# Softplus remainder and early expert selection move from VectorE to GpSimd in an eight-core selective-scan and expert-layer kernel

**Profile.** The page is one execution under the profiler, slowest core; times in us unless marked ns, Lnnn a source line. Parts: engine busy times, 40 slices in busy tenths (PEclk is TensorE's granted clock), DMA queues, the critical chain, the costliest instruction groups (busy, mean ns, idle before and its releaser), DMA issues.

```text
span 735.8 us, 6661 instructions; the slowest of 8 cores (726.1 to 735.8 us)
## 1 busy us (share of the span) xinstructions
PE 576.8 (78%) x1774; PEld 256.2 (35%) x1774; DVE 617.6 (84%) x885; ACT 477.6 (65%) x846; POOL 530.4 (72%) x256
## 2 busy tenths in 40 slices
PE   8896889789755686797786798787459577899994
PEld 3342334234211131242221252222025353466783
DVE  2496897589898999998999996998998987795646
ACT  3667877889776677777776667655854468431633
POOL 0056777758699889999889997866999879881000
PEclk9998899999977699899699887677658598599897
DMA  4187553058903636464734350515553030000000
GB/s 136 50 270 227 175 173 115 17 188 273 241 0 105 199 107 223 104 215 133 200 111 133 82 190 0 175 57 158 100 140 118 0 116 0 1 0 15 3 13 29
DMA packets 28171, 84.46 MB, mean 115 GB/s; under 512 B 3851, under 2 KB 5397, under 8 KB 22758
## 3 DMA queue, kind: packets, MB, share of 16 engines
q1 hardware_dynamic: 28134, 84.04, 38.3%
HBM read 57.41 MB, written 9.83 MB: 91 GB/s over the span
## 4 chain that ended last, share of the span: by engine, by line
PE 49%; ACT 16%; DVE 15%; issue 10%; POOL 6%; DMA 3%; SPq 1%; DVEq 0%; ACTq 0%; POOLq 0%
DVE h L1366 8%; PE mb L1472 7%; PE mb L1503 6%; PE fb L1514 5%; ACT da L893 5%; PE fb L1503 5%; PE y L1649 4%; DVE u L1340 3%; POOL u L973 3%; POOL p L987 3%; PE mb L1540 2%; DMA dtx_s<-dtx_d 2%; PE y L1472 1%; PE fb L1589 1%; PE fb L1627 1%
## 5 line engine op out<-in xcount | busy, mean ns | idle before, releaser
L1366 DVE TENSOR_TENSOR_SCAN h<-da,state,u 128x512 f32<-128x512 f32 x256 | 311.8, 1263 | 12.3 <-ACT da L893 11.3
L987 POOL TENSOR_TENSOR p<-h,c_rows 128x2048 f32<-128x2048 f32 (+1 forms) x78 | 288.0, 3698 | 45.8 <-DVE h L1366 36.0
L893 ACT ACTIVATE da<-dt_s,a_neg 128x512 f32<-128x512 f32 x384 | 256.2, 686 | 78.4 <-DVE h L1366 70.8
L973 POOL TENSOR_TENSOR u<-dtx_s,b_rows 128x512 f32<-128x512 f32 (+2 forms) x95 | 231.9, 2443 | 36.1 <-DVE h L1354 31.7
L1649 PE MATMUL y<-p,fold 128*32 128x512 f32 x504 | 80.3, 717 | 33.6 <-POOL p L987 33.6
L1354 DVE SCALAR_TENSOR_TENSOR h<-da,u 128x512 f32<-128x512 f32 x128 | 82.6, 683 | 16.1 <-ACT da L893 13.7
L1340 DVE TENSOR_TENSOR u<-b_ps,dtx_s 128x1024 f32<-128x1024 f32 x64 | 89.5, 1399 | 4.3 <-ACT b_ps L802 2.2
L1514 PE MATMUL fb<-x_t,fw 128*128 128x512 f32 x128 | 64.2, 626 | 7.4 <-ACT xi L773 3.3
L1503 PE MATMUL mb<-xi,fw 128*128 128x512 f32 x112 | 51.0, 598 | 6.9 <-ACT xc L775 4.9
L1472 PE MATMUL mb<-zs,ident 128*128 128x512 f32 x48 | 32.8, 772 | 22.2 <-DVE dt_and_rows L1159 11.2
L1503 PE MATMUL fb<-xi,fw 128*128 128x512 f32 x64 | 34.3, 686 | 9.4 <-ACT xi L773 9.4
(11 more groups left out here) (310 smaller groups left out, 855.8 us busy)
## 6 DMA issues: line engine op xcount, KB each, us to landing
dt_s<-dt_d SPq DMA_DIRECT2D x16, 1024.0 KB, 8.2
dtx_s<-dtx_d SPq DMA_DIRECT2D x16, 1024.0 KB, 10.4
dt_s<-p SPq DMA_DIRECT2D x32, 256.5 KB, 3.1
dtx_s<-dt_and_rows SPq DMA_DIRECT2D x32, 256.0 KB, 2.7
b_rows<-bc SPq DMA_DIRECT2D x5, 1024.0 KB, 6.6
dt_d<-dt_and_rows SPq DMA_DIRECT2D x16, 256.0 KB, 2.5
dtx_d<-dt_and_rows SPq DMA_DIRECT2D x16, 256.0 KB, 2.1
c_rows<-bc SPq DMA_DIRECT2D x16, 256.0 KB, 6.2
```

What stands on the lines that cost most here:

```text
L893: nc.scalar.activation(da[s % DA][:, :], src, ACT.Exp, scale=a_neg[:, w.dir, s:s + 1]).then_inc(s_exp, 1)
L973: nc.gpsimd.tensor_tensor(u[:, at + own:at + 4, :], dtx_s[:, i % 2, own:4, :], b_rows[:, w.buf, q:q + 1, :].broadcast_to([P, 4 - own, T]), ...
L987: op = nc.gpsimd.tensor_tensor(p[:, to:to + count, :], h[:, at:at + count, :], c_rows[:, q:q + 1, :].broadcast_to([P, count, T]), ALU.mult)
L1366: nc.vector.tensor_tensor_scan(h[:, s % RING, :], da_s, u_s, state[:, w.dir, s:s + 1], ALU.mult, ALU.add).then_inc(s_scan, 1)
```

**Timings so far.**

- time, median of 3 runs (lowest to highest): 732.45 us (731.72 to 734.8)
- profiled execution: its time, span of its slowest core: 737.65 us, 735.8 us
- spans of the 8 cores: 726.1 to 735.8 us
- busy: VectorE (DVE): 617.6 us, 84%
- busy: TensorE matmuls (PE): 576.8 us, 78%
- busy: GpSimd (POOL): 530.4 us, 72%
- busy: ScalarE (ACT): 477.6 us, 65%

**Task.**

```python
dt = jax.nn.softplus(x_dbl[..., :DT_RANK] @ dt_W.T + dt_b)
def step(h, ins):
    x_t, dt_t, B_t, C_t = ins
    dA = jnp.exp(dt_t[..., None] * A)
    h = dA * h + (dt_t * x_t)[..., None] * B_t[:, None, :]
    y = jnp.einsum('bdn,bn->bd', h, C_t)
    return (h, y)
...
activation = jnp.sqrt(jax.nn.softplus(logits))
top_vals, top_idx = jax.lax.top_k(activation, K)
combine = jnp.sum(jax.nn.one_hot(top_idx, E, dtype=X.dtype) * top_vals[..., None], axis=-2)
...
x = _layernorm(x + _L0_attn_ref(...))
x = _layernorm(x + _L0_ffn_ref(...))
```

**Change tried.** The `d` term of fronts 3, 4 and 5 (12 instructions of 128x512) is computed on GpSimd, at steps 27, 31, 35 and 39 of GpSimd's list, where VectorE had it at 31, 35, 39 and 43. TensorE's `sm` waits for it there. For the two early units the selection (rank below 1.5, times the root) goes from one VectorE instruction `q6` to two on GpSimd, `p6` and `q6`. The `e` part of the early units, which adds epsilon to two variances, becomes two instructions of one column each. The tables of all engines move a number of other parts by one to five steps (a table part is cut where marked).

```diff
@@ -95,50 +95,52 @@
...
-POOL_3 = table((-12, "hs0"), (-6, "hl2"), (-6, "hs1"), (-4, "hl3"), (-2, "hs2"), (-2, "hs3"), (1, "hl0"), (8, "hl1"))
-DVE_3 = table((31, "d0"), (35, "d1"), (36, "dx0"), (39, "d2"), (40, "dx1"), (43, "d3"), (43, "dx2"), (48, "dx3"))
+DVE_3 = table((36, "dx0"), (40, "dx1"), (43, "dx2"), (46, "dx3"))
+POOL_3 = table((-12, "hs0"), (-6, "hl2"), (-6, "hs1"), (-4, "hl3"), (-2, "hs2"), (-2, "hs3"), (1, "hl0"), (8, "hl1"),
+               (27, "d0"), (31, "d1"), (35, "d2"), (39, "d3"))
...
-DVE_FULL = table((31, "d0"), (35, "d1"), (36, "dx0"), (39, "d2"), (40, "dx1"), (43, "d3"), (43, "dx2"), (46, "dx3"))
-POOL_FULL = table((2, "hs0"), (2, "hl2"), (6, "hs1"), (6, "hl3"), (10, "hs2"), (14, "hs3"), (18, "hl0"), (22, "hl1"))
+DVE_FULL = table((36, "dx0"), (40, "dx1"), (43, "dx2"), (46, "dx3"))
+POOL_FULL = table((2, "hs0"), (2, "hl2"), (6, "hs1"), (6, "hl3"), (10, "hs2"), (14, "hs3"), (18, "hl0"), (22, "hl1"),
+                  (27, "d0"), (31, "d1"), (35, "d2"), (39, "d3"))
...
-           (23, "lg"), (23, "lc"), (23, "q1"), (23, "q2"), (23, "q3"), (24, "q4"), (24, "q5"), (32, "q6"), (42, "m0"),
+           (23, "lg"), (23, "lc"), (23, "q1"), (23, "q2"), (23, "q3"), (24, "q4"), (24, "q5"), (42, "m0"), (44, "m1"),
-           (28, "z3"), (28, "k3"))),
+           (28, "z3"), (28, "k3"), (28, "p6"), (28, "q6"))),
...
@@ -946,6 +948,12 @@
                         pool.wait_ge(s_pe, FRONT.pe_at(f, f"c{by}"))
                     pool.wait_ge(s_pool, FRONT.pool_at(f, f"hs{by}"))
                     op = nc.gpsimd.tensor_copy(xi[:, k % 2, 0:TAPS - 1], halo[:, of.dir, k, :])
+                elif kind == "d":
+
+                    pool.wait_ge(s_act, FRONT.act_at(f, f"E{k}"))
+                    if k:
+                        pool.wait_ge(s_pe, FRONT.pe_at(f, f"sm{k - 1}"))
+                    op = nc.gpsimd.tensor_scalar(soft_d(f, k), soft_e(f, k), 1.0, -1.0, ALU.add, ALU.add)
                 else:
 
                     pool.wait_ge(s_act, FRONT.act_at(f, f"X{k}"))
@@ -1033,9 +1041,19 @@
                 elif name == "z3":
                     pool.wait_ge(x.m_pool, x.pool["y3"])
                     op = nc.gpsimd.tensor_tensor(x.root, sq, x.root, ALU.mult)
-                else:
+                elif name == "k3":
                     pool.wait_ge(x.m_pool, x.pool["z3"])
                     op = nc.gpsimd.tensor_tensor(x.root, x.soft, x.root, ALU.mult)
+                elif name == "p6":
+
+                    pool.wait_ge(x.m_dve, x.dve["q5"])
+                    op = nc.gpsimd.tensor_scalar(x.rank, x.rank, 1.5, None, ALU.is_lt)
+                else:
+
+                    pool.wait_ge(x.m_pool, x.pool["p6"])
+                    pool.wait_ge(s_set_pool, 1 + len(early))
+                    op = nc.gpsimd.tensor_tensor(x.comb[:, :, 0:NEXP], x.rank,
+                                                 x.root.rearrange("p (t e) -> p t e", t=2), ALU.mult)
                 op.then_inc(x.m_pool, 1)
 
             def window(w):
@@ -1186,7 +1204,11 @@
                 elif kind == "e":
                     n = int(k) - 1
                     dve.wait_ge(x.m_dve, x.dve[f"v{2 * n + 1}"])
-                    op = nc.vector.tensor_scalar(x.veps[:, n, :], x.mv[:, n, :, 1], EPS, None, ALU.add)
+                    if x.tail:
+                        op = nc.vector.tensor_scalar(x.veps[:, n, :], x.mv[:, n, :, 1], EPS, None, ALU.add)
+                    else:
+                        for t in range(2):
+                            op = nc.vector.tensor_scalar(x.veps[:, n, t:t + 1], x.mv[:, n, t, 1:2], EPS, None, ALU.add)
                 elif kind in "xyz":
 
                     v, y = x.roots[int(k) - 1]
@@ -1279,11 +1301,8 @@
                         op = nc.vector.tensor_reduce(x.rank, x.cmp_gt, AX.X, ALU.add)
                     else:
 
-                        if x.tail:
-                            dve.wait_ge(x.m_dve, x.dve["k3"])
-                        else:
-                            dve.wait_ge(x.m_pool, x.pool["k3"])
-                        dve.wait_ge(s_set_pool, 1 + len(units if x.tail else early))
+                        dve.wait_ge(x.m_dve, x.dve["k3"])
+                        dve.wait_ge(s_set_pool, 1 + len(units))
                         op = nc.vector.scalar_tensor_tensor(x.comb[:, :, 0:NEXP], x.rank, 1.5,
                                                             x.root.rearrange("p (t e) -> p t e", t=2),
                                                             ALU.is_lt, ALU.mult)
@@ -1463,7 +1482,10 @@
                 elif name[:2] == "sm":
 
                     i = int(name[2])
-                    pe.wait_ge(s_dve, FRONT.dve_at(f, f"d{i}"))
+                    if f.at > WARM:
+                        pe.wait_ge(s_pool, FRONT.pool_at(f, f"d{i}"))
+                    else:
+                        pe.wait_ge(s_dve, FRONT.dve_at(f, f"d{i}"))
                     pe.wait_ge(s_act, FRONT.act_at(f, f"L{i}"))
                     if f.at == 0 and i == 2:
                         pe.wait_ge(s_set_dve, SETUP_DVE + 2)
@@ -1589,7 +1611,7 @@
                             mm = nc.tensor.matmul(x.up[g % len(x.up)][:, (e % 2) * UNIT:(e % 2 + 1) * UNIT], w1[:, k, e, :],
                                                   x.x1_t[:, k, :], start=(k == 0), stop=(k == 1))
                 elif name == "ct":
-                    pe.wait_ge(x.m_dve, x.dve["q6"])
+                    pe.wait_ge(*((x.m_dve, x.dve["q6"]) if x.tail else (x.m_pool, x.pool["q6"])))
                     pe.wait_ge(x.m_act, x.act["h8"])
                     pe.wait_ge(s_set_pool, 1 + len(units if x in late else early))
                     for t in range(2):
```

More of the change, by code:

```diff
@@ L97 @@
 DVE_0 = table((0, "c1"), (0, "c3"), (1, "d0"), (1, "g0"), (1, "l0"), (1, "t0"), (1, "ss0"), (1, "dx0"), (2, "d1"),
-              (2, "g1"), (2, "l1"), (2, "t1"), (2, "ss1"), (2, "dx1"), (3, "d2"), (3, "d3"), (69, "ss2"),
-              (69, "dx2"), (76, "ss3"), (76, "dx3"))
+              (2, "g1"), (2, "l1"), (2, "t1"), (2, "ss1"), (2, "dx1"), (3, "d2"), (3, "d3"), (68, "ss2"),
+              (69, "dx2"), (76, "ss3"), (78, "dx3"))
 POOL_0 = table((0, "hs0"), (0, "hl2"), (0, "hs1"), (0, "hl3"), (0, "hs2"), (0, "hs3"), (0, "hl0"), (0, "hl1"))
 PE_1 = table((-55, "x0"), (-51, "x1"), (-50, "c0"), (4, "x2"), (6, "c1"), (6, "x3"), (9, "c2"), (12, "c3"),
-             (23, "xp"), (26, "dt0"), (31, "dt1"), (32, "sm0"), (37, "dt2"), (38, "sm1"), (43, "dt3"), (44, "sm2"),
+             (23, "xp"), (26, "dt0"), (31, "dt1"), (32, "sm0"), (36, "dt2"), (38, "sm1"), (43, "dt3"), (44, "sm2"),
              (50, "sm3"))
@@ L107 @@
               (48, "E3"), (50, "L3"))
[L108 to L112, removed]
+DVE_1 = table((31, "d0"), (36, "ss0"), (37, "d1"), (37, "dx0"), (42, "ss1"), (43, "d2"), (43, "dx1"), (45, "d3"),
+              (47, "ss2"), (49, "dx2"), (54, "ss3"), (55, "dx3"))
@@ L113 @@
+POOL_1 = table((-52, "hs0"), (-52, "hl2"), (-52, "hs1"), (4, "hl3"), (6, "hs2"), (8, "hs3"), (15, "hl0"), (19, "hl1"))
+PE_2 = table((-30, "k0"), (-16, "x0"), (-15, "x1"), (-13, "c0"), (-9, "x2"), (-8, "c1"), (-4, "x3"), (-3, "c2"),
+             (4, "c3"), (8, "k1"), (12, "k2"), (12, "xp"), (16, "dt0"), (20, "z0"), (21, "dt1"), (22, "sm0"),
              (26, "z1"), (27, "dt2"), (28, "sm1"), (30, "z2"), (33, "dt3"), (35, "sm2"), (40, "z3"), (40, "sm3"),
-             (46, "k3"))
-ACT_2 = table((-26, "K0"), (-10, "X0"), (-7, "X1"), (-5, "V0"), (-3, "X2"), (-1, "V1"), (1, "X3"), (5, "V2"),
[1 row of a table removed]
+             (44, "k3"))
@@ L117 @@
+ACT_2 = table((-26, "K0"), (-15, "X0"), (-8, "X1"), (-6, "V0"), (-4, "X2"), (-2, "V1"), (0, "X3"), (4, "V2"),
[1 row of a table added]
               (24, "Z0"), (25, "L0"), (26, "A1"), (26, "R1"), (28, "E1"), (29, "D0"), (30, "Z1"), (31, "L1"),
               (31, "A2"), (32, "R2"), (33, "E2"), (35, "L2"), (35, "D1"), (36, "Z2"), (38, "A3"), (38, "R3"),
[1 row of a table removed]
[1 row of a table added]
 DVE_2 = table((21, "d0"), (27, "d1"), (28, "dx0"), (33, "d2"), (33, "dx1"), (39, "d3"), (41, "dx2"), (46, "dx3"))
-POOL_2 = table((-10, "hs0"), (-7, "hl2"), (-7, "hs1"), (-2, "hs2"), (-2, "hl3"), (2, "hs3"), (3, "hl0"), (7, "hl1"))
+POOL_2 = table((-11, "hs0"), (-8, "hl2"), (-8, "hs1"), (-3, "hs2"), (-3, "hl3"), (1, "hs3"), (2, "hl0"), (6, "hl1"))
@@ L122 @@
 PE_3 = table((-17, "x0"), (-14, "c0"), (-12, "x1"), (-7, "x2"), (-6, "c1"), (-5, "x3"), (-1, "c2"), (-1, "c3"),
-             (18, "xp"), (25, "dt0"), (29, "dt1"), (30, "sm0"), (33, "dt2"), (36, "sm1"), (37, "dt3"), (39, "sm2"),
+             (18, "xp"), (25, "dt0"), (29, "dt1"), (30, "sm0"), (33, "dt2"), (36, "sm1"), (37, "dt3"), (43, "sm2"),
              (44, "z0"), (47, "sm3"), (47, "z1"), (49, "z2"), (52, "z3"))
@@ L134 @@
                 (40, "sm2"), (44, "sm3"), (46, "z0"), (49, "z1"), (51, "z2"), (54, "z3"))
-ACT_FULL = table((0, "X0"), (4, "V0"), (6, "X1"), (7, "V1"), (11, "X2"), (15, "V2"), (17, "X3"), (21, "V3"),
[3 rows of a table removed]
```

(22 more changed lines are left out.)

**Estimate beforehand.** VectorE was taken to set the pace, GpSimd close behind. Of at most 22.6 us removed, 7 us of the remainders' 13.9 and 3 of 8.7 us at the last window were counted: 10 us less, 722.5 us, range 715 to 731 us.

**Effect.** New time over old: 1.0156, so slower.

The changed kernel takes 741.73 us (median of 4 runs, 740.72 to 751.3) where the kernel before takes 732.09 us (median of 4, 729.79 to 734.8): a ratio of 1.0156, 95% interval 1.0112 to 1.0201. It is slower. The kernel before is not the same everywhere: beside the experiments it took 750.13 us on one chip (747.39 to 752.6) and 749.14 us on another (733.97 to 751.35).

The account below looks back on a forecast made before the run.

Parts of the forecast that it names:

- that the work fits into GpSimd's idle time: Three full-front windows: 12 added GpSimd instructions, at most 15.4 us, against 43.9 us idle; only some 14 us idle per window.
- The bound of 1.28 us: GpSimd: time of a two-input instruction over 512 columns, taken as the most each of the 12 added instructions costs.
- that half of 13.9 us comes back on VectorE: Full-front windows: 12 remainders of 1.157 us leave VectorE, 13.9 us; half counted, 7 us, as GpSimd becomes the next limit.
- That VectorE set the pace before: From 175 to 560 us: VectorE busy 362.7 of 385 us, GpSimd close behind with 341.1 us.
- That instructions of VectorE were held up behind GpSimd: VectorE's remainder, selection (1918 ns) and epsilon (1087 ns) read as held up behind a GpSimd instruction.
- 1157 ns: VectorE's time for a remainder where GpSimd was running, against 424 ns at the start of the kernel.
- the 3 us counted: Last window: 3 us counted of the 8.7 us, since GpSimd and the experts' chain take over there.
- The way to the other side: Strongest case for slower: full 15.4 us added on GpSimd, only 8.7 us gained at the end, 739 us.
- Its step, that remainders waiting on GpSimd hold up the products behind them: GpSimd issues in order: a remainder waiting for ScalarE's exponential or the sum before it holds up products behind it.
- Its 15.4 us: Slower case: the 12 added GpSimd instructions count in full, at most 15.4 us.
- its 8.7 us at the end: Slower case: VectorE's only gain, from two selections 3.8 us, idle time 1.9 us and about 3 us of epsilon.
- The outcome that it stood for: Whole kernel slower by over 0.5%, chance 0.08; faster by over 0.5% had 0.76, within 0.5% 0.16.

**Why the prediction was wrong.**

The prediction was 722.5 us, 10 us faster; measured were 741.7 us, 9.6 us slower. The change moves the remainder of the softplus, d = (e + 1) - 1, of the three windows that compute full fronts (2, 3 and 4) from VectorE to GpSimd. The remainder goes into a sum on TensorE, and the sum into a product with dt on VectorE.

**The main cause.** GpSimd took over the pace in the part of each window where the remainders stand. The 12 GpSimd instructions of 1.92 us, 23.1 us together, lengthen those three windows. On core 1 the windows grew by 14 us in sum, from 327.5 to 341.5 us, while GpSimd's busy time in them grew by 21.5 us, from 299.2 to 320.6 us. A window has 16 groups of four scans, and four of them hold the remainders. In these, GpSimd's idle time fell from 11.4 to 1.0 us over the three windows, and these groups alone grew by 11.2 us, from 87.5 to 98.7 us. With the remainder alone moved and nothing else, the kernel was slower by 1.62% (1.24% to 2.0%). With only the remainder put back on VectorE, the first two of the windows were at 108 to 110 us again on all cores, where the change had made them 111.5 to 114.2 us. With the whole change but the remainder cut to 64 of its 512 columns (0.43 us each), all three were at 107.8 to 109.5 us. The last window of core 1 was 6.0 us shorter and its window 2 started 1.2 us later; with the 14 us that makes the 9.3 us by which this core's span grew.

**What failed: that the work fits into GpSimd's idle time.** The step held at most 15.4 us against 43.9 us of idle time. Both sizes were off. The bound of 1.28 us came from a two-input product of the same size; the two-operation `tensor_scalar` took 1.92 us. The idle time came from the slowest core, number 4. Its stretch from 175 to 560 us was cut wider than the three windows, which lie between 193.4 and 535.5 us, but inside them it is much the same, 42.7 us. The reason is that window 4 of that core had two remainders held up for 4.8 and 4.1 us on VectorE, and after each GpSimd stood 6 to 7 us. On core 1, without them, GpSimd had 28.4 us idle in the three windows. And the place counts, not only the sum: only 11.4 us of it lay in the groups where the remainders stand, and 23.1 us had to go there.

**What failed: that half of 13.9 us comes back on VectorE.** That VectorE set the pace before was right: it was busy in 85.7 of the 87.5 us of those groups on core 1. That instructions of VectorE were held up behind GpSimd was right: put one step later, the 14 remainders took 32.7 us and the kernel 766.0 us. But 1157 ns was the mean of 14 on that same troubled core, two of over 4 us, two of 1.4 us and the others 0.4 to 0.7 us. On core 1 the 12 took some 6.9 us (7.7 us for 14, less two of 0.42). And the relief was worth little: with the remainder cut to 64 columns VectorE had 7.4 us less to do in the three windows than with the remainder on VectorE, GpSimd 3.6 us more, and the windows took 326.0 us in place of 327.0 us. For the remainder, what the change removes is above all a chance: in the profiled execution before, two cores of eight paid some 15 us in one window and the six others did not. Nor are single long windows all gone: two cores of the changed kernel, run again, took 119.5 and 121.4 us for the window that takes 113 to 116 us on the others.

**The saving came back as waiting.** VectorE's idle time before the product with dt rose from 0.5 to 16.2 us on core 1 in the three windows. The sum now waits for a GpSimd instruction that stands behind 4.5 us and 1.3 to 2.4 us of other products; even with the remainder cut to 0.43 us, 6.2 us of this waiting were there. It can't be scheduled away simply: with those products two steps later the kernel took 773.3 us, because they free the bank of the next sum.

**What held.** The end of the kernel gained somewhat more than the 3 us counted: the middle of the eight cores' last windows fell from 136.3 to 132.3 us, and on core 1 from 138.5 to 132.5 us. With the remainder alone moved it stayed at 136 us, so this gain belongs to the rest of the change. On one chip the whole change beat the remainder alone by 3.7 us, 742.9 against 746.6 us. How much of that is the selection, the epsilon or the slots was not separated. The way to the other side that the prediction named, 739 us, came close in time, in part by luck. Its step, that remainders waiting on GpSimd hold up the products behind them, isn't what cost the time: on core 1 GpSimd waited only 1.0 us at the remainders, and their own length is what cost. Its 15.4 us lie near the 14 us measured because the instructions took 23.1 us and part of that went into idle time, and its 8.7 us at the end were 6.0 us on core 1. The outcome that it stood for was given too small a chance, 0.08.

**Still open.** The groups with the remainders explain 11.2 of the 14 us on core 1. Where the other 3 us come from was not isolated; the sum that comes later is a likely reason, but was only argued. With an instruction of the same kind on GpSimd for which nothing waited, and the remainder on VectorE, the first two windows were 111.8 to 113.1 us instead of 108.1 to 110.3 us. That fits GpSimd's time as the cause but doesn't isolate it, since the remainders on VectorE were then held up (15.9 us for 14 against 9.5 us).

**What to carry to other kernels.**

Before moving work to a second engine, look for its idle time in the steps where the work will stand, not in the average of the window: here 11.4 us lay there and 23.1 us came. Compare several cores, not the slowest alone: a stall on the slowest core makes idle time on its other engines that isn't there in an even run. If both engines are over 90% busy, price the instruction in its own form on the new engine; here it cost 1.5 times what another form of its size did. Ask also what the relief is worth: with the moved instruction made nearly free, the windows were only 1 us shorter, so even a low price on GpSimd would have avoided the loss but gained little in them. Look at single durations and not only the mean when an instruction can be held up: 0.4 and 4.8 us call for another remedy (start it before the other engine's long instruction, or make it short) than a steady 1.2 us does.

**What was not expected of the hardware.**

GpSimd's `tensor_scalar` with two additions on 128x512 took 1.923 us, and 0.434 us on 128x64: (1.923 - 0.434) / 448 = 3.3 ns a column. Its two-input `tensor_tensor` took 1.277 us on 512 columns and 4.517 us on 2048, 2.1 ns a column. At this size one input and two operations were dearer than two inputs and one operation. In place on a tile of its own it took 2.09 us. The Trainium skill, page "GPSIMD Engine Reference", section "Elementwise — side-by-side cycle accounting", gives 4497 ns for a two-input add of 2048 columns; the trace agrees, with 4517 ns for the product.

A VectorE instruction of 0.40 us took up to 4.79 us where GpSimd had started 0.02 us before it. The two cores with two of these in a window took 124 us for it where the others took 109 us. Adding the epsilon to two values in one VectorE instruction took 1087 ns in the mean on core 4, and 2035 ns on core 1; as one-column instructions it took 146 ns each.
